# The products down of a fused loop, moved ahead of the attention pieces in seven of eight slots

## The edit

In all slots but the third (m = 2), TensorE runs the product down of its slot directly behind the product up, and the attention pieces of that slot come after both. Slot 2 keeps its order: up, pieces, down. Nothing else is altered: the same instructions, buffers and semaphores, and the rows of ACT, DVE, POOL and SP are the same in the same order.

```diff
                 for m in range(NM):
                     if live(t):
                         pe_up(pe, t, p, m)
+                    if m < 2:
+                        if live(t - 1):
+                            pe_down(pe, t - 1, NM - 2 + m)
+                    elif m > 2 and live(t):
+                        pe_down(pe, t, m - 2)
                     if m == 0:
                         if live(t - 2):
                             pe_qkT(pe, t - 2)
...
                         if live(t - 2):
                             pe_mT(pe, t - 2, p)
-                    if m < 2:
-                        if live(t - 1):
-                            pe_down(pe, t - 1, NM - 2 + m)
-                    elif live(t):
-                        pe_down(pe, t, m - 2)
+                    if m == 2 and live(t):
+                        pe_down(pe, t, 0)
```

## The computation

```python
x = x + L0_attn(layernorm(x))        # 16 heads, RoPE, causal softmax
x = x + L0_ffn(layernorm(x))         # silu(gate) * up, 1024 wide, then down
x = x + L1_attn(layernorm(x))        # 16 query heads, 4 key/value heads, with biases
x = x + L1_ffn(layernorm(x))         # 8 experts, top 2
```

```python
gate, up = split(h @ w_gate_up.T)    # 1024 columns each
out = (silu(gate) * up) @ w_down.T
```

## Baseline

| | us |
|---|---|
| median of 3 runs (1353.55 to 1359.85) | 1353.84 |
| the profiled execution's own time | 1356.59 |
| its span, first to last instruction | 1354.9 |
| TensorE busy | 1127.6 (83%) |
| DVE, ACT, POOL busy | 736.6, 636.2, 451.4 |
| mean granted TensorE clock | 0.885 |

### One profiled run, no edit

How to read it: one execution, slowest core, us unless ns; L and a number is a source line. 1 busy time by engine, 2 the same in 40 slices (tenths; PEclk the granted TensorE clock), 3 DMA queues, 4 the chain that set the end, 5 groups by cost and what they waited for, 6 DMA issues and landing times.

```text
span 1354.9 us, 27587 instructions
## 1 busy us (share of the span) xinstructions
PE 1127.6 (83%) x8482; PEld 922.8 (68%) x8482; DVE 736.6 (54%) x1985; ACT 636.2 (47%) x1308; POOL 451.4 (33%) x612
## 2 busy tenths in 40 slices
PE   3989999999987999999999999988762189998870
PEld 2666666666655998888888888877542167776650
DVE  3566766667642655556555656555334254444542
ACT  2155555555543436656666666655231045553330
POOL 4244444444322111133333333342346200005516
PEclk8599999999986999989898989899555589998895
DMA  6344434334320901111110101011222123334535
GB/s 210 111 133 117 137 113 130 119 119 133 115 81 15 308 21 35 29 35 41 32 44 31 44 31 44 32 67 36 76 74 68 63 79 100 97 102 141 148 121 175
DMA packets 99156, 122.17 MB, mean 90 GB/s; under 512 B 16118, under 2 KB 87996, under 8 KB 99068
## 3 DMA queue, kind: packets, MB, share of 16 engines
q1 hardware_dynamic: 92156, 102.17, 24.4%
q0 software_dynamic: 6912, 18.88, 4.4%
HBM read 64.37 MB, written 56.10 MB: 89 GB/s over the span
## 4 chain that ended last, share of the span: by engine, by line
PE 58%; DVE 13%; ACT 10%; issue 10%; DMA 2%; POOL 2%; POOLq 1%; another core or an unknown queue 1%; SPq 1%; DVEq 1%; ACTq 0%
PE bank L888 4%; PE bank L801 3%; PE bank L1503 3%; PE bank L1504 3%; PE bank L1505 3%; DVE a_negm L1216 2%; PE bank L803 2%; PE bank L802 2%; PE bank L600 2%; PE bank L1516 2%; PE bank L575 2%; PE bank L590 2%; PE bank L592 2%; PE bank L591 2%; PE bank L615 2%
## 5 line engine op out<-in xcount | busy, mean ns | idle before, releaser
L1097 ACT ACTIVATE a_prob<-bank 128x512 f32<-128x512 f32 x192 | 114.3, 598 | 137.4 <-PE bank L888 136.9
L1216 DVE TENSOR_REDUCE a_negm<-bank 128x2 f32<-128x512 f32 (+1 forms) x192 | 130.0, 685 | 37.8 <-PE bank L855 37.7
L1503 PE MATMUL bank<-b_xF_hi,wff_hi 128*128 128x256 f32 x512 | 147.7, 289 | 2.2 <-DVE b_xF_lo L1862 1.4
L1504 PE MATMUL bank<-b_xF_lo,wff_hi 128*128 128x256 f32 x512 | 146.9, 287 | 0.0
L1505 PE MATMUL bank<-b_xF_hi,wff_lo 128*128 128x256 f32 x512 | 145.9, 285 | 0.0
L745 POOL DMA_INDIRECT m_ring<-y_sorted,b_k_rows x64 | 62.0, 969 | 224.7 <-DMA y_sorted<-m_y 160.2
L1321 POOL TENSOR_SCALAR_AFFINE_SELECT a_prob<-a_prob 128x1024 f32<-128x1024 f32 x64 | 70.1, 1096 | 172.9 <-ACT a_prob L1097 172.9
L855 PE MATMUL bank<-a_K,a_Q 48*128 48x256 f32 (+1 forms) x512 | 111.4, 319 | 0.0
L888 PE MATMUL bank<-a_Q,a_K 50*128 50x256 f32 (+1 forms) x512 | 108.7, 315 | 1.8 <-DMA a_Q<-bias_rows 1.4
L1870 DVE TENSOR_TENSOR b_hf<-bank,b_sg 128x256 f32<-128x256 f32 x128 | 54.1, 423 | 99.5 <-ACT b_sg L1724 98.0
L1503 PEld LDWEIGHTS bank<-b_xF_hi,wff_hi 128*128 128x128 f32 x512 | 100.1, 196 | 2.8 <-DVE b_xF_lo L1862 1.8
(11 more groups left out here) (269 smaller groups left out, 3316.5 us busy)
## 6 DMA issues: line engine op xcount, KB each, us to landing
scr<-a_split SPq DMA_DIRECT2D x64, 256.0 KB, 2.4
a_Q<-scr SPq DMA_DIRECT2D x192, 64.0 KB, 2.2
a_K<-scr SPq DMA_DIRECT2D x192, 64.0 KB, 2.3
m_xs<-x_sorted SPq DMA_DIRECT2D x78, 128.0 KB
y_sorted<-m_y SPq DMA_DIRECT2D x78, 128.0 KB
x_sorted<-b_r_zeros SPq DMA_DIRECT2D x1, 6016.0 KB, 20.0
parts<-b_split SPq DMA_DIRECT2D x16, 256.0 KB
out<-x_res SPq DMA_DIRECT2D x16, 256.0 KB
```

The lines of the kernel that those rows point to most:

```text
L1097: nc.scalar.activation(o, src, ACT.Exp, scale=float(HD) ** -0.5).then_inc(S.exps, 1)
L1216: nc.vector.tensor_reduce(R.negm[:, p, j, c0:c0 + n], ps[bank][:, :].rearrange("p (h k) -> p h k", h=n), axis=AX.X, op=ALU.max, negate=Tru ...
L1503: pe.matmul(o, wh, xh, start=(c == 0), stop=False)
L1504: pe.matmul(o, wh, xl, start=False, stop=False)
```

## Expected

TensorE bounds the loop, losing time to slot 6 waits set by ACT's chain and to clock falls. Waits 9.1 + falls 15.0 = 24.1 us off 1356.6 (1332.5) or the median (1329.7): forecast 1330, range 1321 to 1346.

## Timing with the edit

The kernel now needs 1.6% less time.

The changed kernel takes 1332.89 us (median of 4 runs, 1331.96 to 1336.58) against 1353.69 of the kernel before (4 runs, 1353.36 to 1359.85). The ratio is 0.9841, with an interval from 0.9807 to 0.9875. Its profiled execution took 1333.82 us, with a span of 1332.1. The forecast was 1330, with a range from 1321 to 1346.

The account below looks back on a forecast made before the run.

Parts of the forecast that it names:

- The ACT chain stays: From slot 2's SiLU, ACT's 15.64 us chain to the third row unit stays; slot 3's exp keeps 0.74 us cover.
- rival (b): Pieces 0.72 us later use up slot 3's exp cover, ACT's chain slides, no change: 1350 to 1357 us; chance 0.09.
- The wait term: Slot 6, third row-score unit waiting for the row maximum: down(4) ahead shortens 1.40 to 0.68 us, 9.1 us in all.
- R: End of the third row-score unit's wait in slot 6, taken as set by ACT.
- What is late next: Output projection's waits (3.2 us), set by a DVE chain, stay; so does the residual wait before down(0).
- The clock term: Five TensorE clock falls in the loop, behind the 1.4 us waits, go: 5 x 3.0 = 15.0 us.
- Rival (a): Clock falls stay or come as often in other steps, only the waits gain: 1344.7 us; chance 0.16.
- rival (c): Slower: falls in each of eleven steps, six more at 3.0 us: 1362.7 us; chance 0.05.

Follow-up runs that it names:

- The fourth experiment: Kernel before, with DVE's row maximum of unit 1 moved in slot 5 ahead of the product with the gate: 1321.36 us, ratio 0.9708.

## Looking back

### Why the prediction held

**The ACT chain stays: right.** The stretch from the SiLU of slot 2 to that of slot 5 in the changed kernel (window of ACT alone: length, busy, granted clock, DMA, GB/s) answers to the earlier trace rows, and the exp of slot 3 to the earlier trace rows:

```profile
704.29:718.83 14.54, 14.37 (x23) 1.00 0.07 17
```

```profile
709.08 1.28 ACT L1781 ACT_TABLE_LOAD   x1
710.37 0.60 ACT L1781 ACTIVATE b_prob<-bank 128x512 f32<-128x512 f32 x1
```

It was 14.53 with 14.35 busy. The score unit's last matmul, one group later, starts at 709.36 and ends at 709.64. That is 0.73 us ahead of the exp, behind a table load that started earlier still. The cover that rival (b) saw as hardly enough was enough: the load stands in front of the exp whether the unit is early or not, so nothing of the 0.74 was used up in ACT's time.

**The wait term: right.** The forecast was 9.1 us; the slot 6 waits shrank by 16.6 - 7.7 = 8.9. The six matmuls took the 0.72 assumed. TensorE's timeline of the changed kernel answers to the earlier trace rows:

```profile
718.37 0.28 PE L1516 MATMUL bank<-wff_hi,b_h_hi 128*128 128x256 f32 x1
...
718.97 0.28 PE L1518 MATMUL bank<-wff_hi,b_h_lo 128*128 128x256 f32 x1
719.93 0.39 PE L1576 MATMUL bank<-maskb,identb 128*128 128x512 bf16 x1 [0.69 <-issue]
```

and DVE's reduction still starts 0.73 us ahead of R, behind the product with the gate, as in the earlier trace rows:

```profile
718.86 0.42 DVE L1872 TENSOR_TENSOR b_hf<-bank,b_sg 128x256 f32<-128x256 f32 x1 [1.27 <-ACT b_sg L1726]
719.20 0.68 DVE L1935 TENSOR_REDUCE b_negm<-bank 128x2 f32<-128x512 f32 x1
```

Eleven of the twelve waits gave 0.65 to 0.71 us each, 7.4 together, and t = 3's its 0.42. The last 0.99 is t = 15's wait, which the forecast left at 0.27. It is gone, but TensorE's waits and its clock are others in that step, and the step came out 0.4 us longer than before (36.88 against 36.51), so it isn't a gain of the change.

**What is late next: right.** The products down still wait 4.5 us in 12 times for the residual, and the output projection 0.48 to 0.68 in the loop, as in the earlier trace rows. Its total of 5.2 us in 7 times holds two waits more, one of 1.48 us in t = 15, where before had 3.12, and one of 0.58 in t = 16, where before has 1.31 past the end of its list.

**The clock term: right, in kind and in price.** Five falls at 3.0 us made 15.0, and 15.0 were measured. The argument, that 0.7 us waits have no fall and 1.4 us ones do, was a comparison of different places, and no row of before could settle it. The run with the longer ACT chain does: 1.3 us in the same place, with the same order, and the falls return. Rival (a) would have left them, and rival (c), a fall in every step, found none.

**The page.** That the falls in mid-kernel hang on waits as short as these goes against what the Trainium skill (TensorE: Matmul & The Clock Gate, "Why this matters for your kernels") says, which lays them to longer idle gaps. By it the sum would have been 9.1 us; the run gave 22.8 in the span. The measurement decides: in this kernel waits of 1.3 to 1.4 us in slot 6 were followed by a fall about every other time, and waits of 0.7 us there never.

**The total.** Forecast 24.1 us, measured 22.8 in the spans and 20.8 in the medians. In the ten steps themselves the two terms come to 22.25, where the same terms of the forecast make 22.2. The rest of the difference is in parts that the forecast set to nothing: 3.2 us lost ahead of the first product up, where the program is the same, and 3.3 won behind t = 14. That these two nearly cancel is luck. Over the kernels run, the first product up starts anywhere from 429.6 to 445.5 us, with a mean granted clock of 0.96 ahead of the earliest and of 0.91 ahead of the latest, so those 3 us are the spread of single executions and no effect of the change.

**What the forecast didn't ask.** It named the chain to DVE's reduction and took its place in the queue as given. The fourth experiment shows that it was the cheaper thing to move.

### What to carry to other kernels

The reordering of one engine paid where it shortened a wait that ended last: of seven slots one gave everything, and an eighth would have lost it. Before moving the waiting engine's work, look at what the releaser waits for in its own queue: an instruction whose operand is long there, standing behind one that waits for another engine, can go in front of it. And a wait of TensorE has to be priced twice, in its own length and in what the clock takes behind it: here 0.7 us of wait a step was worth 7.2 us in ten steps, and the falls that went with it 15.

### What the runs showed of the hardware

**Short waits and the clock.** Waits of 1.3 to 1.4 us in slot 6 were followed by a fall to half clock in five of eleven steps before and in six of eleven with the longer ACT chain; waits of 0.64 to 0.71 us there in none of eleven, neither with the whole change nor with slot 6 alone. Of four slot 6 waits of 0.94 to 1.08 us with slot 2 moved too, two were followed by one, and of eleven waits of 1.62 us in slot 2 seven. A fall that lasted 6.8 us cost 3.0 us, one of 10.2 us 4.6; the seven in slot 2 lasted 3.4. Why one such wait has a fall and the next hasn't, with the same instructions around it, stays open: before, the falls come every second step, and in the longer chain also in two steps running.

**Late instructions behind the hardware loop.** The first written-out step behind the hardware loop, t = 14, starts without delay, but in slots 0 and 1 of t = 15 ACT stands idle for 3.1 to 6.8 us in every kernel, and in most of them DVE too, for 2.0 to 6.3, with no releaser that the trace names. It puts most of this down to "remote", that is, to nothing that these engines' semaphores show. DVE in the changed kernel, then DVE and ACT in the kernel with all but slot 6:

```profile
891.45 0.17 DVE L336 COPY b_r_both<-bank 128x16 f32<-128x16 f32 x1 [2.03 <-remote]
```

```profile
916.86 0.17 DVE L336 COPY b_r_both<-bank 128x16 f32<-128x16 f32 x1 [6.32 <-remote]
916.90 0.36 ACT L1793 CAST b_oT_hi<-bank 64x256 fp32r<-64x256 f32 x1 [6.82 <-remote]
```

The step from t = 14's wait to t = 15's takes 35.6 to 42.5 us in the kernels run, the two longest with all but slot 6. While the two engines stand, POOL issues eight indirect DMAs that write zeros for the routing (L432), which no earlier step has. That the engines wait for these, or for their next code, would fit, but no run tested either.
